# Self attention in row and column tiles of TensorE, with the mask and the maximum in one VectorE instruction

### Which function is being tuned?

```python
q, k, v = Wq(layernorm2(x)), Wkv(layernorm2(x))      # 16 heads of 16; layernorm2: normalised twice
q, k = rotary(q, |x'|), rotary(k, |x'|)              # angles by position, scaled by the row's norm
q, k = layernorm_head(q) * ln_g + ln_b, layernorm_head(k) * ln_g + ln_b
s = q @ k.T * 16**-0.5 ; s[key > query] = -inf       # per batch and head, 256 x 256, causal
x = x + softmax(s) @ v @ Wo + bo
```

### What does the change do?

The scores of a head now take 32 rows of q and k as they are (rows 32i to 32i + 31 of the PE array, each head into its own PSUM bank), and the product with v gives 32 output partitions per head (column tiles), with a second pass of a 32-column matrix of ones for the sums, so that the result comes out transposed and `w_o` is padded to match. A unit is one batch and four heads with both query tiles; there are 16. The mask is added and the maximum is taken by one `tensor_tensor_reduce` per head and tile, GpSimd's subtraction is gone, and ScalarE's exponent has the negative maximum as its bias, one instruction per head and tile. The reciprocals of the sums are taken over 128 x 256 elements. The output projection of a batch runs among the units. In the tiles ahead of it, the scaling of the rotation angles and the squares move to ScalarE, the gain to GpSimd. `k_own` and its memset are gone (`v` and `w_o` are set to zero instead), and x is loaded by the stage itself.

```diff
+                sp.dma_start(x[:], w["x"].rearrange("b (t p) d -> p (b t) d", p=P)).then_inc(x_loaded, 16)
+                sp.dma_start(ident[:], w["ident"]).then_inc(x_loaded, 16)
...
+                sp.dma_start(causal[:], w["causal"]).then_inc(late_loaded, 16)
+                sp.dma_start(b_o[:], w["bo"].partition_broadcast(P)).then_inc(late_loaded, 16)
+                sp.wait_ge(zeroed, 1)
+                for j in range(4):
+                    sp.dma_start(w_o[PAD * j:PAD * j + HD0], w["Wo"].rearrange("(g j d) n -> j d g n", j=4, d=HD0)[j]).then_inc(out_loaded, 16)
...
-                nc.gpsimd.memset(v[:, :, :, HD0:HD0 + 1], 1.0)
-                nc.gpsimd.memset(k_own[:], 0.0).then_inc(zeroed, 1)
...
+                nc.gpsimd.memset(w_o[:], 0.0).then_inc(zeroed, 1)
+                nc.gpsimd.memset(v[:], 0.0).then_inc(zeroed, 1)
...
                 for t in range(TILES):
 
-                    gp.wait_ge(centred, t + 1)
+                    gp.wait_ge(rot_ready, t + 1)
...
+                    gp.wait_ge(gained_ready, t + 1)
+                    gp.wait_ge(hinv_ready, t + 1)
...
-                for j in range(JOBS):
-                    nk, m = keys(j), j % 4
-                    gp.wait_ge(mx_ready, j + 1)
-                    nc.gpsimd.tensor_tensor(sm[:, m, :, 0:nk], sm[:, m, :, 0:nk], bcast(mx[:, m, :], 2, nk),
-                                            ALU.subtract).then_inc(sm_lowered, 1)
...
-                nc.vector.tensor_scalar(rs[:, 0, :], mean_var[:, :, 1], 1e-5, None, ALU.add).then_inc(rs_ready, 1)
+                nc.vector.tensor_scalar(rs[:, 0, :], mean_var[:, :, 1], 1.0 + 1e-5, 1e-5 * 1e-5, ALU.mult, ALU.add).then_inc(rs_ready, 1)
...
+                link(nc.vector.reciprocal(size[:, 0, :], size[:, 0, :]))
...
+                link(nc.vector.reciprocal(rs[:, 2, :], rs[:, 1, :]))
...
+                nc.vector.tensor_copy(ident_b[:], ident[:]).then_inc(ident_ready, 1)
+                ve.wait_ge(loaded, 16 * 14)
...
+                def waves_of(t):
...
+                    nc.vector.tensor_tensor(by_cos[:], qk_v, turn[:, t, 0, :].unsqueeze(1).unsqueeze(3).to_broadcast(wide), ALU.mult)
+                    link(nc.vector.tensor_tensor(by_sin[:], qk_v, turn[:, t, 1, :].unsqueeze(1).unsqueeze(3).to_broadcast(wide), ALU.mult))
...
+                def rotate(t):
+                    if t >= 2:
+                        ve.wait_ge(gained_ready, t - 1)
+                    rot_v = rot[:, t % 2].rearrange("p h (d e) -> p h d e", e=2)
+                    nc.vector.tensor_tensor(rot_v[:, :, :, 0], by_cos[:, :, :, 0], by_sin[:, :, :, 1], ALU.subtract)
+                    link(nc.vector.tensor_tensor(rot_v[:, :, :, 1], by_cos[:, :, :, 1], by_sin[:, :, :, 0], ALU.add))
+                    link(nc.vector.tensor_reduce(hstat[:, t % 2, 0, :], rot[:, t % 2], AX_X, ALU.add))
+                    link(nc.vector.tensor_scalar(hstat[:, t % 2, 1, :], hstat[:, t % 2, 0, :], 1.0 / HD0, None, ALU.mult))
+                    nc.vector.tensor_tensor(rot[:, t % 2], rot[:, t % 2], bcast(hstat[:, t % 2, 1, :], 2, HD0), ALU.subtract).then_inc(rot_ready, 1)
...
+                def vary(t):
+                    ve.wait_ge(squared, t + 1)
+                    link(nc.vector.tensor_reduce(hstat[:, t % 2, 0, :], squares[:], AX_X, ALU.add))
+                    nc.vector.tensor_scalar(hstat[:, t % 2, 2, :], hstat[:, t % 2, 0, :], 1.0 / HD0, 1e-5, ALU.mult, ALU.add).then_inc(hvar_ready, 1)
+
+                def invert(t):
+                    ve.wait_ge(hrs_done, t + 1)
+                    if t >= 2:
+                        ve.wait_ge(divided, t - 1)
...
+                ve.wait_ge(zeroed, 2)
                 take_qkv(0)
                 for t in range(TILES):
+                    waves_of(t)
+                    if t >= 1:
+                        invert(t - 1)
+                    rotate(t)
                     if t + 1 < TILES:
                         take_qkv(t + 1)
-
-                    nc.vector.tensor_scalar(turn[:, 0, :], cos[:, t % QT, :], rs[:, 5, t:t + 1], None, ALU.mult)
-                    link(nc.vector.tensor_scalar(turn[:, 1, :], sin[:, t % QT, :], rs[:, 5, t:t + 1], None, ALU.mult))
...
-                    link(nc.vector.tensor_tensor(sq, rot[:], rot[:], ALU.mult))
...
-                    link(nc.vector.tensor_tensor(gained[:, t % 2], rot[:], bcast(ln_g[:], 1, 2 * HEADS), ALU.mult))
-                    ve.wait_ge(hrs_done, t + 1)
...
+                def mask(u):
+                    ve.wait_ge(scores_ready, u + 1)
+                    if u >= 3:
+                        ve.wait_ge(probs_t, u - 2)
+                    for t in range(QT):
+                        span = slice(t * P, t * P + (t + 1) * P)
+                        for i in range(4):
+                            last = nc.vector.tensor_tensor_reduce(sm[:, u % 3, i, span], ps[:, 4 + i, span], causal[:, SEQ - (t + 1) * P:SEQ],
+                                                                  1.0, 3.0 * MASKED, ALU.add, ALU.max, mx[:, u % 4, t, i:i + 1])
+                        last.then_inc(mx_ready, 1)
+                    ve.wait_ge(mx_ready, QT * (u + 1))
+                    if u >= 4:
+                        ve.wait_ge(probs_ready, u - 3)
+                    nc.vector.tensor_scalar(less[:, u % 4], mx[:, u % 4], -float(HD0) ** -0.5, None, ALU.mult).then_inc(less_ready, 1)
+
+                def normalise(u):
+                    b, g = divmod(u, GROUPS)
+                    ve.wait_ge(pv_done, u + 1)
+                    link(nc.vector.reciprocal(inv[:], ps[:, 3, SEQ:2 * SEQ]))
+                    nc.vector.tensor_tensor(att[:, g, b * SEQ:(b + 1) * SEQ], ps[:, 3, 0:SEQ], inv[:], ALU.mult).then_inc(att_ready, 1)
+                    ve.wait_ge(att_ready, u + 1)
+
+                def add_out(b):
+                    ve.wait_ge(out_ready, b + 1)
+                    if b == 0:
                         ve.wait_ge(bias_added, 1)
-                    nc.vector.tensor_tensor(x[:, t, :], x[:, t, :], ps[:, 4 + t % 4, 0:DM], ALU.add).then_inc(out_taken, 1)
+                    nc.vector.tensor_tensor(x[:, QT * b:QT * (b + 1), :], x[:, QT * b:QT * (b + 1), :],
+                                            ps[:, 3, :].rearrange("p (t n) -> p t n", t=QT), ALU.add).then_inc(out_taken, 1)
+
+                ve.wait_ge(late_loaded, 32)
+                for k in range(UNITS_SELF + GROUPS):
+                    if k < UNITS_SELF:
+                        mask(k)
+                    if k >= 2 * GROUPS - 1 and k % GROUPS == GROUPS - 1:
+                        add_out(k // GROUPS - 1)
+                    if 0 <= k - 3 < UNITS_SELF:
+                        normalise(k - 3)
...
+                    for t in range(QT * b, QT * (b + 1)):
+                        last = nc.scalar.activation(turn[:, t], wave[:, :, t % QT, :], ACT.Identity, scale=size[:, 2, t:t + 1])
+                        last.then_inc(turn_ready, 1)
...
                 def deviate(t):
+                    ac.wait_ge(rot_ready, t + 1)
+                    if t >= 1:
+                        ac.wait_ge(hvar_ready, t)
+                    nc.scalar.activation(squares[:], rot[:, t % 2], ACT.Square).then_inc(squared, 1)
...
+                    bank = ps[:, 2 * (t % 2):2 * (t % 2) + 2, :].rearrange("p a (g n) -> p a g n", g=4)
+                    nc.scalar.copy(q_t[:, :, t * P:(t + 1) * P], bank[:, 0])
+                    nc.scalar.copy(k_t[:, :, t * P:(t + 1) * P], bank[:, 1]).then_inc(qkt_ready, 1)
 
                 deviate(0)
                 for t in range(TILES):
                     if t + 1 < TILES:
...
+                def exponent(u):
+                    ac.wait_ge(less_ready, u + 1)
                     for i in range(4):
...
+                        for t in range(QT):
+                            part = sm[:, u % 3, i, t * P:t * P + (t + 1) * P]
+                            last = nc.scalar.activation(part, part, ACT.Exp, bias=less[:, u % 4, t, i:i + 1], scale=float(HD0) ** -0.5)
+                    last.then_inc(probs_ready, 1)
+
+                def copy_pt(u):
+                    ac.wait_ge(probs_t, u + 1)
+                    if u >= 2:
+                        ac.wait_ge(pv_done, u - 1)
+                    nc.scalar.copy(p_t[:, u % 2, :], ps[:, 0:3, :].rearrange("p a n -> p (a n)")).then_inc(pt_ready, 1)
+
+                for u in range(UNITS_SELF):
+                    exponent(u)
+                    if u >= 1:
+                        copy_pt(u - 1)
+                copy_pt(UNITS_SELF - 1)
...
+                pe.wait_ge(qkv_taken, TILES)
+
+                def score(u):
+                    b, g = divmod(u, GROUPS)
+                    if u >= 1:
+                        pe.wait_ge(mx_ready, QT * u)
+                    for t in range(QT):
+                        for i in range(4):
+                            rows = slice(PAD * i, PAD * (i + 1))
```

(140 more changed lines are left out.)

146 lines of the change are left out of this document (41 added, 105 removed).

### What did one profiled run look like?

One profiled execution on the slowest core, in us unless ns is written; L12 is line 12 of the kernel. 1 busy time (PEld: TensorE's weight loads), 2 busy tenths in 40 slices (PEclk: granted clock), 3 DMA queues, 4 the chain that ended last, 5 costly groups with the idle time before them and its releaser, 6 DMA issues. The chain is left out here.

```text
span 1935.0 us, 25602 instructions
## 1 busy us (share of the span) xinstructions
PE 1633.1 (84%) x8098; PEld 942.0 (49%) x8098; DVE 1414.9 (73%) x2776; ACT 777.1 (40%) x1847; POOL 1149.5 (59%) x979
## 2 busy tenths in 40 slices
PE   3579969574527799999999999989999999999887
PEld 2457846352213355545545555545545555554444
DVE  7956345766786878878888888787887787786455
ACT  1344345451343353433444434444444344343242
POOL 4234246003025677976877887767897777776542
PEclk9789889687767999999999999999999999999979
DMA  2000071100040000000000000000000000000020
GB/s 59 1 1 1 1 255 35 44 1 28 0 151 33 1 1 1 1 35 1 1 1 1 1 35 1 1 1 1 1 1 1 1 1 1 1 1 1 1 66 22
DMA packets 27804, 38.20 MB, mean 20 GB/s; under 512 B 4628, under 2 KB 24344, under 8 KB 27416
## 3 DMA queue, kind: packets, MB, share of 16 engines
q1 hardware_dynamic: 27672, 36.57, 5.6%
HBM read 35.51 MB, written 1.05 MB: 19 GB/s over the span
## 5 line engine op out<-in xcount | busy, mean ns | idle before, releaser
L1865 POOL TENSOR_TENSOR stream_acc<-stream_acc,stream_p 128x512 f32<-128x512 f32 x448 | 570.8, 1277 | 212.4 <-ACT stream_p L1788 208.1
L1788 ACT ACTIVATE stream_p<-stream_lowered 128x512 f32<-128x512 f32 (+1 forms) x480 | 302.4, 630 | 678.3 <-DVE stream_lowered L1925 676.9
L1730 PE MATMUL stream_banks<-stream_p,stream_v 128*128 128x512 f32 (+1 forms) x960 | 490.0, 592 | 0.9 <-ACT stream_p L1788 0.9
L1925 DVE TENSOR_TENSOR stream_lowered<-stream_banks,stream_shift_all 128x512 f32<-128x512 f32 (+1 forms) x480 | 329.8, 687 | 187.5 <-PE stream_banks L1717 161.2
L1932 DVE TENSOR_REDUCE stream_tops<-stream_banks 128x1 f32<-128x512 f32 (+1 forms) x512 | 322.6, 630 | 35.2 <-PE stream_banks L1703 35.2
L1703 PE MATMUL stream_banks<-stream_k_t_hi,stream_q_t_hi 128*128 128x512 bf16 (+1 forms) x512 | 185.8, 363 | 33.5 <-DVE stream_tops L1932 31.7
L1730 PEld LDWEIGHTS stream_banks<-stream_p,stream_v 128*128 128x128 f32 (+1 forms) x960 | 175.2, 190 | 57.5 <-ACT stream_p L1788 2.7
L1717 PE MATMUL stream_banks<-stream_q_t_hi,stream_k_t_hi 128*128 128x512 bf16 (+1 forms) x480 | 182.8, 381 | 0.0
L1717 PE MATMUL stream_banks<-stream_q_t_hi,stream_k_t_lo 128*128 128x512 bf16 (+1 forms) x480 | 181.9, 379 | 0.0
L1717 PE MATMUL stream_banks<-stream_q_t_lo,stream_k_t_hi 128*128 128x512 bf16 (+1 forms) x480 | 181.9, 379 | 0.0
L1870 POOL TENSOR_TENSOR stream_by_cos<-stream_by_cos,stream_by_sin 128x512 f32<-128x512 f32 x96 | 120.3, 1253 | 50.6 <-DVE stream_by_sin L1960 50.4
(11 more groups left out here) (401 smaller groups left out, 3102.8 us busy)
## 6 DMA issues: line engine op xcount, KB each, us to landing
memory_raw_t<-in_ctx_t SPq DMA_DIRECT2D x4, 1601.0 KB, 8.9
cross_ctx_t<-in_ctx_t SPq DMA_DIRECT2D x4, 1601.0 KB, 7.5
memory_raw<-in_ctx SPq DMA_DIRECT2D x4, 1536.0 KB
cross_w_raw_q<-in_L_xattn_Wq SPq DMA_DIRECT2D x1, 2048.0 KB, 11.9
cross_w_raw_o<-in_L_xattn_Wo SPq DMA_DIRECT2D x1, 2048.0 KB, 19.4
moe_raw_up<-in_L_ffn_wi SPq DMA_DIRECT2D x8, 256.0 KB, 4.8
model_x<-in_x SPq DMA_DIRECT2D x1, 1024.0 KB, 5.4
ffn_raw_fc<-in_L_ffn_w_fc SPq DMA_DIRECT2D x1, 1024.0 KB, 5.0
```

The lines of the kernel that those rows point to most:

```text
L1730: nc.tensor.matmul(ps[:, 2 + n, :], v[0:r, g % 2, t, :], p32[0:r, step % 4, :], start=(t == 0), stop=(t == KT - 1)).then_inc(weighed, 1)
L1788: nc.scalar.activation(p32[0:r, step % 4, :], lowered[0:r, step % 3, :], ACT.Exp, scale=SCALE).then_inc(p32_ready, 1)
L1865: nc.gpsimd.tensor_tensor(acc[0:r, g % 2, cols], acc[0:r, g % 2, cols], p32[0:r, step % 4, :], ALU.add).then_inc(acc_ready, 1)
L1925: nc.vector.tensor_tensor(lowered[0:r, step % 3, :], ps[0:r, step % 2, :], shift_all[0:r, g % 2, n * HALF:(n + 1) * HALF], ALU.add).then_i ...
```

### What were the times without the change?

| | us |
|---|---|
| median of 3 runs | 1935.43 |
| lowest and highest | 1934.2, 1939.39 |
| profiled execution: time, span | 1936.83, 1935.0 |

### Faster or slower?

Faster: a run takes 3.0% less time than it did.

The changed kernel takes 1879.34 us (median; 1877.48 to 1880.99), where the kernel before took 1936.45 us: a ratio of 0.9704, with a 95% interval of 0.9687 to 0.9721, or 57 us less. The profiled execution took 1880.99 us, with a span of 1878.9 us.

A forecast was written before the change was run, and what follows sets the result against it. It took GpSimd's memset to hold up the opening, VectorE to pace the tiles and TensorE to limit attention, with VectorE limiting it afterwards. Savings of 12 + 14 + 14 = 40 us, plus 2 us for copies, gave 1893 us, between 1868 and 1918.

The forecast's parts named there:

- The opening: Start of the stage: without GpSimd's memset of k_own, load block and two square roots, TensorE starts some 12 us earlier.
- the tiles: Eight tiles before attention: VectorE sets the pace and loses work, 8.94 to about 7.2 us each, 14 us saved.
- the sum for the attention: Attention with output projection: 16 units take 101 us, filling and draining some 13, 114 in all, 14 us less.
- VectorE becomes the limit: Attention after the change: VectorE limits it if the array's four tiles work at the same time, 6.3 us a unit.
- The rival account: Attention before: hand-overs, above all through GpSimd, limited 32 short jobs; shorter chain alone wins 15 us or more; no chance given.
- the copies into k_own: Copies that go with k_own: 2 us saved, added to the other terms.
- the price of a unit: Attention, VectorE per unit: masked columns about 3.3 us, reciprocal 1.8 us; with product, bias and residual 6.3 us.
- filling and draining: Attention, besides its 16 units: some 13 us.
- The way to the other side: Attention: array tiles run one after the other, 10.2 us a unit with transposes and projection, 1956 us; slower had chance 0.07.

### Why was the prediction right, and which of its terms missed?

The prediction was 1893 us, 43 us less than before; 1879.34 us were measured, 57 us less. The direction, the engines that limit and the range held. The opening was sized well, the tiles 4 us low, and the sum for the attention was made of two terms that both missed, by 26 and by 16 us, with opposite signs. That the total came within 14 us is in part luck.

**The main cause.** Of the 57 us, 25 are won in attention and output projection, because four heads now use TensorE at once: their scores in four row tiles, their products with v in four column tiles. The other 32 are won ahead of the attention, where a memset of GpSimd no longer holds up VectorE and VectorE has less work in each tile. TensorE had been busy for 124.4 of the 128.6 us; afterwards it is busy for 80.3 of 103.5 us. The larger part of that fall is the scores: they kept TensorE busy for 50.1 us before and 17.2 us after, with the same number of moving columns (24576). The products, sums included, went from 48.6 to 24.1 us. Two runs took the tiles away again. With all scores in one row tile (and so not the right scores), everything else left as it was, a unit's scores took 2.88 instead of 0.94 us, and the kernel 1911.78 us, 32 more than with the row tiles; a part of the 32 goes with a lower granted clock, whose reason stays open. With each product on the whole array, with the same moving columns but weights of 128 columns instead of 32, a unit's products took 5.5 instead of 1.5 us, a unit 7.88 instead of 4.67 us, and the kernel 1936.95 us. That this is the time before the change is chance: the old product moved 17 columns a matmul, was another form, and was not tried together with the row tiles. So it isn't shown how much the column tiles bring against the old product; shown is that the new form needs them. The Trainium skill, TensorEngine Tiling (Array Packing), section Tiling Modes, says that different tiles can load weights and multiply in parallel; the trace agrees for multiplying in row tiles (0.94 us against 2.88) and, for loads and products together, in column tiles (1.5 us against 5.5).

**VectorE becomes the limit, as predicted.** In the unit of 4.67 us VectorE has no gap. With the addition of the mask and the maximum as separate instructions again, that part grew from 2.3 to 3.7 us, the unit to 6.1 us and the kernel to 1902.45 us. So the fused instruction matters, but only once TensorE is out of the way: put alone into the kernel before, with the bias on ScalarE and without GpSimd's subtraction, it brought 8 us (1929.0 us). There TensorE was busy for 119.6 of 120.9 us. The rival account, that the hand-overs between engines and above all the one through GpSimd had set the time, would have had that run win 15 us or more.

**The opening: 12 us expected, 11.8 measured.** An instruction of 8 columns had taken 8.46 us until GpSimd's memset of 16384 columns ended. With a memset of that size put back, with nothing using it, the first transpose started 7.6 us later and the kernel took 1888.05 us, 8.7 us more. The rest was not tried apart, but the two timelines account for it: the statistics start 2.1 us earlier (7.01 instead of 9.16 us), without the load block ahead of them, and from the end of the instruction of 8 columns to the normalised x it takes 0.9 instead of 2.3 us, with one square root there instead of three.

**The tiles: 16 us expected, 20.0 measured.** The step was right in kind: VectorE set the pace, and work was taken from it. With the squares and the gain back on VectorE a tile took 8.0 us instead of 6.79, and the kernel 1887.99 us. The size was low by 0.4 us a tile (7.2 expected, 6.79 measured), and the run-up to the first tile and the tail behind the last, 3.0 and 1.9 us shorter, had been counted with 2 us only, for the copies into k_own. The angle scalings alone had cost more than their work: the second of them, of 8 columns, took 1.28 us beside GpSimd's addition.

**The attention: 14 us expected, 25 measured.** Here the step that failed is the price of a unit, 6.3 us expected and 4.67 measured. The reciprocal of 256 columns was priced right from those of 32 (1.8 us expected, 1.75 measured). The mask and maximum in eight instructions was not: 3.3 us was expected, 1.8 by columns and a fixed part of some 0.2 us for each instruction that no row stood behind, and a unit's eight took 2.3 us. From start to start they are 0.35 us apart at 256 columns and 0.21 us at 128, although the means of their records are 420 and 287 ns and each has a read of 84 ns behind it: the records overlap, so here a mean is no cost to be multiplied. What was left of the 6.3 us, 1.2 us for the product, the negative maximum and the residual, took 0.54 us without the residual, which comes once in four units (0.69 us). Over 16 units the unit was priced 26 us too high. On the other side, filling and draining were put at 13 us, with nothing for the ends of batches, and all this took 103.5 - 16 x 4.67 = 28.8 us. A unit at the end of a batch takes 8.4 us, because the output projection (3.72 us) and the products share one PSUM bank, and product, division, projection, residual and the next product follow one another. These lines of the timeline after (start us, us) show it:

```profile
114.36 3.72 PE L471 MATMUL self_banks<-self_w_o,self_att 128*128 128x256 f32 x16
...
118.12 0.69 DVE L312 TENSOR_TENSOR model_x<-model_x,self_banks 128x512 f32<-128x512 f32 x1 [1.26 <-PE self_banks L471]
...
118.96 0.86 PE L461 MATMUL self_banks<-self_p_t,self_v 128*32 128x256 f32 x16 [0.87 <-DVE model_x L312]
```

**The way to the other side did not come.** It asked that the tiles of the array run one after the other, with 7.7 us a unit for scores and products, and 1956 us in all. With the tiles given up the scores took 2.9 us and the products 5.5, 8.4 together, where the changed kernel takes 0.9 and 1.5: the danger was real in size, and the array does run its tiles together.

### What carries over to other kernels?

When an engine is busy for 97% of a stage (124.4 of 128.6 us), first take work from that engine: here the shorter chain on the other engines brought 8 us alone, and of it the fused mask was worth 23 us once TensorE's share had fallen. Small heads (32 rows of contraction, or 32 columns of output) belong side by side in the array: a unit's scores took 0.94 us where one row tile took 2.88, and its products 1.5 us where the whole array took 5.5. After such a step, price the next engine instruction by instruction from the spacing of starts in the timeline rather than from the means, look for reciprocals over wide tiles (1.75 us for 256 columns), and look for a PSUM bank that two steps must share.

### What did the runs show of the hardware that was not expected?

- GpSimd's work holds up VectorE's additions of two SBUF tensors and small `tensor_scalar` instructions, but not its reductions. In the tiles after the change an addition of two SBUF tensors over 256 columns takes 1.29 us (median of L258) instead of 0.42 while GpSimd multiplies, and ends just behind it. A `tensor_scalar` of 32 columns (L260), which has one input, takes 0.41 us beside GpSimd's addition, where the same form takes 0.18 us with GpSimd idle (L266), and the reduction between these two, beside GpSimd as well, keeps its 0.69 us. The Trainium skill, GPSIMD Engine Reference, section Key points, names contention with VectorE instructions that have two SBUF inputs; this trace agrees, with the 1.29 us of L258.

```profile
L258 DVE TENSOR_TENSOR self_rot<-self_by_cos,self_by_sin x8: 418/1287/1291, 22.9 to 69.6; 128x256 f32<-128x256 f32 x8
```

  One tile in the timeline after:

```profile
62.72 1.06 POOL L202 TENSOR_TENSOR self_gained<-self_gained,self_hinv 128x512 f32<-128x512 f32 x1 [2.24 <-DVE self_hinv L272]
...
62.77 1.29 DVE L258 TENSOR_TENSOR self_rot<-self_by_cos,self_by_sin 128x256 f32<-128x256 f32 x1
63.86 1.33 POOL L206 TENSOR_TENSOR self_padded<-self_gained,self_ln_b 128x512 f32<-128x512 f32 x1
64.09 0.69 DVE L259 TENSOR_REDUCE self_hstat<-self_rot 128x32 f32<-128x512 f32 x1
64.81 0.41 DVE L260 TENSOR_SCALAR self_hstat<-self_hstat 128x32 f32<-128x32 f32 x1
```

- TensorE's granted clock can stay below full speed although the engine has no gap: 0.80 with 17.3 of 17.3 us busy, in the kernel with all scores in one row tile, against 1.00 in the changed kernel at the same place. These are means between the levels of 1.2 and 2.4 GHz, and a unit took 7.28 us there against 5.71 us at 1.00 later in the same kernel. Ahead of it, from 80.7 to 100 us, TensorE had been busy for 14.4 of 19.3 us at a granted 0.50 (the lower level); the changed kernel had been busy there for 13.2 us at 0.67. Why the clock rose later in the one kernel than in the other was not found.
